# Four graph layers in one kernel: the wave products in full float32, a message product moved ahead, and all queues in a new order

## The chip, the cores and the metric

The kernel runs on one core of a Trainium2 chip. The metric is the device time of one execution in microseconds (us). Before the change the median of three runs is 1272.57 us (1272.54 to 1275.96).

## What is computed

128 graphs of 128 nodes, with 128 features per node, pass through four layers. Each layer normalises its input, works on it with the graph's adjacency matrix, and adds the result. Cut to what matters:

```python
h   = layernorm(x)
# layer 0
h1  = relu(bn(conv1(h)));  conv = bn(conv2(h1))      # conv2: 17 taps over the nodes, pad 8
s   = h @ w_se.T;          A = exp(-dist(s, s)) * adj
msg = relu(h @ w_msg.T + b_msg);   nmp = A @ msg
gru = GRUCell([relu(conv + h), nmp], h);             x1 = x + gru
# layer 1
h   = relu(layernorm(x1)); norm = rowsum(adj) ** -0.5
hom = (adj @ (h @ theta * norm)) * norm;   het = h @ W_h
g   = sigmoid(h @ W_t + b_t);              x2 = x1 + elu(g * hom + (1 - g) * het)
# layer 2: norms, relu, h @ W_rel and h @ W_root with adj, residual -> x3
# layer 3: layernorm, relu, (1+eps) h + adj @ h, then a 128-512-128 perceptron with rmsnorm and silu
```

## The kernel before

The work runs in groups of four graphs (`PER = 4`, `GROUPS = 32`), in three stages after some setup. Every engine has its own queue, written out by hand as a function `turn` that is called once per group. In `g = t.back(2)` the group is the one that lies two turns back, so one turn of an engine works on several groups at different depths of the pipeline. The order of the pieces inside `turn` is the order of the engine; waits on semaphores tie the engines together.

**Setup** (`table`, `make_gram`, `make_waves` and what stands beside them). The four weight transfers and the tables of sines and cosines come first, then VectorE (DVE) splits the weights into a high and a low part, and only then do TensorE (PE) and ScalarE (ACT) begin (`dve_setup, PREPARED`).

**Stage 1** (`turn1`). The 17-tap convolution is done through a transform over the nodes with 136 places: both the signal and the taps are turned into 136 waves, multiplied wave by wave, and turned back. Per group PE turns the normalised input (L452), does conv1 (L446), the waves of the taps in four calls of 136 columns from 17 partitions (L541, L568) and the waves of the signal in four calls of 136 columns (L549, L554). ACT copies them into `spectrum[P, GRAPHS, LENGTH]` and `filters[P, P, LENGTH]`, with the wave as the innermost axis.

**Stage 2** (`turn2`, 34 steps of four waves). ACT gathers the four waves out of both arrays and rounds them to the fast float32 format (fp32r): `ws_hi` L796, `xs_hi` L797, and the sine part with its sign turned, L798. DVE makes the low parts (L1095, L1098), GpSimd (POOL) turns the sign of one of them (L1379). PE does each product in three fp32r calls, high by high, high by low, low by high (`wave_products`, 12 calls per step, L498 to L502). ACT and DVE copy half of the result each into `y_out`, and SyncE (SP) stores it to `y_dram`.

**Stage 3** (`turn3`, 32 groups and 5 turns more to drain). The rest of layer 0 and layers 1 to 3. Three helpers carry the products:

```python
def per_graph(out, lhs, rhs, ...):      # 4 calls in full float32, 128 columns each
def split_product(out, name, ...):      # 3 calls in fp32r, 512 columns each
def two_products(out, hi, lo, ...):     # 2 graphs, 3 fp32r calls of 256 columns each
```

The names that the prediction speaks of: `message` (PE L446 `bank<-weights,h`, DVE L1311, ACT L929), the row sums of the adjacency (ACT L927, four instructions that also accumulate), `h1n` (DVE L1273, four instructions of 128x128) and its turn on PE (L452), `square` (DVE L1280), `h2nn` (DVE L1286, four instructions of 128x128), the low parts `h1_lo` (DVE L1297) and `h2_col_lo` (DVE L1330), the `two_products` for theta and W_h (`hom_het`) and for W_rel and W_root (`rel_root`), and on POOL the power of the degree sums (L1440), `h0_lo` (L1444), `adj_eps` (L1447) and `x2_h2` (L1423). The final addition that gives `result` is DVE L1303.

Of the kernel before, what the change touches and what calls it, by code (L numbers as in the profile page):

```python
# [36 lines left out]
PREPARED = 7  # L37
# [4 lines left out]
STEPS = WAVES // 2  # L42
MAGIC = 1.5 * 2.0 ** 23
# [20 lines left out]
SPLIT, SPLIT_WIDE = places([("conv1", P), ("se", 96), ("ih", 2 * 3 * P), ("hh", 3 * P), ("W1", HID)])  # L64
# [41 lines left out]

def turns(turn, of, last):
    for n in range(of + last):
        turn(Turn(n, of))


def graph_layers(nc, d_x, d_adj, d_adj_rows, d_weights, d_split, d_columns, d_rows, d_taps, d_h0, d_y, d_out):
    with ExitStack() as ctx:
# [16 lines left out]
        hom_het_hi = sb("hom_het_hi", [P, 2 * P], F32R)  # L130
        hom_het_lo = sb("hom_het_lo", [P, 2 * P], F32R)
        rel_root_hi = sb("rel_root_hi", [P, 2 * P], F32R)
        rel_root_lo = sb("rel_root_lo", [P, 2 * P], F32R)
# [10 lines left out]
        bn_bias = sb("bn_bias", [P, 2])  # L144
        norm2_bias = sb("norm2_bias", [P, PER])
# [6 lines left out]
        hidden_n = sb("hidden_n", [P, PER, P])  # L152
# [29 lines left out]
        tap_waves = sb("tap_waves", [P, LENGTH])  # L182
        waves = sb("waves", [P, P])
        waves_rest = sb("waves_rest", [LENGTH - P, P])
        nodes = sb("nodes", [P, 2])

# [7 lines left out]
        with ExitStack() as made_first:  # L194
            tables = early(made_first, "tables", [P, 6, 2, WAVES + 1])
            times, angle, square_angle, turn_count, sine, cosine = (tables[:, n, :, :] for n in range(6))
            waves_out = early(made_first, "waves_out", [P, LENGTH])


        with ExitStack() as both:  # L200
            spectrum = early(both, "spectrum", [P, GRAPHS, LENGTH])
            filters = early(both, "filters", [P, P, LENGTH])
            with ExitStack() as one:
                x_first, h_first = early_ring(one, "x_first", 3), early_ring(one, "h_first", 3)
                h0n, c1n = early(one, "h0n", [P, PER, P]), early_ring(one, "c1n", 2)
                taps = early_ring(one, "taps", 3, [TAPS, PER, P])
            with ExitStack() as two:
                y_out = early_ring(two, "y_out", 3)
                xs_hi, xs_lo = early_ring(two, "xs_hi", 3, dtype=F32R), early_ring(two, "xs_lo", 3, dtype=F32R)
                ws_hi, ws_lo = early_ring(two, "ws_hi", 3, [P, 2, 3, P], F32R), early_ring(two, "ws_lo", 3, [P, 2, 3, P], F32R)  # L210
# [13 lines left out]
        message = ring("message", 2)  # L224
# [17 lines left out]
        h1_hi = sb("h1_hi", [P, PER, P], F32R)  # L242
        h1_lo = sb("h1_lo", [P, PER, P], F32R)
        adj_rows = sb("adj_rows", [P, PER, P])
        row_sum = sb("row_sum", [P, PER])
# [10 lines left out]
        h2_col_hi = sb("h2_col_hi", [P, PER, P], F32R)  # L256
        h2_col_lo = sb("h2_col_lo", [P, PER, P], F32R)
        rel = sb("rel", [P, PER, P])
        h2_col = rel
# [7 lines left out]
        weights_raw = perceptron[:, 0:SPLIT_WIDE]  # L267
        halves = perceptron[:, :].rearrange("p (k b n) -> p k b n", k=2 * CHUNKS, b=PER)
        square, agg = halves[:, 0, :, :], halves[:, 1, :, :]
        w1_turned = x1  # L270
# [27 lines left out]
        rows_loaded = signal("rows_loaded")  # L298
# [4 lines left out]
        c1_summed, c1_ready, spectrum_0_done = signal("c1_summed"), signal("c1_ready"), signal("spectrum_0_done")  # L303
# [1199 lines left out]
```

## Time and profile before

| | |
|---|---|
| median of the runs | 1272.57 us (1272.54 to 1275.96) |
| the profiled execution | 1273.05 us, of which its span is 1271.3 us |
| PE busy | 1131.6 us (89%), 7512 instructions |
| DVE busy | 1124.3 us (88%), 3102 instructions |
| ACT busy | 990.7 us (78%) |
| POOL busy | 663.1 us (52%) |
| mean granted TensorE clock | 0.97 of full speed |
| moved by DMA | 81.02 MB, 64 GB/s over the span |

The busy shares are means over three stages whose limits differ, so the stages are to be read apart. The full float32 calls of PE leave two records each in the trace (four calls show as x8), an fp32r call leaves one. The durations of PE records overlap; what one costs is the distance between starts.

### The profile page before, as it was taken

The page shows a single profiled execution, that of the slowest core. Times are in us where ns is not written, and L with a number is a line of the kernel's source. Part 1 is how long each engine was busy: PE and PEld are TensorE (multiplying, and loading weights), DVE is VectorE, ACT ScalarE, POOL GpSimd, SP SyncE. Part 2 cuts the span into 40 slices and gives each one's busy share as a digit, 9 for nine tenths or more (in the row PEclk, how much of TensorE's full clock was granted, in tenths as well). Part 3 has the DMA queues.
Part 4 walks back from the last instruction along what each step waited for, and adds up shares of the span by engine and source line. Part 5 has one row for each costly group of instructions (what it writes and reads, how often), then busy time and mean ns, then how long its engine had stood idle before and what let it go on. Part 6 is the DMA issues. An engine that isn't in the chain of part 4 may idle for free.

```text
span 1271.3 us, 22776 instructions
## 1 busy us (share of the span) xinstructions
PE 1131.6 (89%) x7512; PEld 991.3 (78%) x7512; DVE 1124.3 (88%) x3102; ACT 990.7 (78%) x2222; POOL 663.1 (52%) x685
## 2 busy tenths in 40 slices
PE   3999955568799999999999999999999999999876
PEld 3888855457688888888888888888888888888765
DVE  5677778835899999999999999999999999999974
ACT  1466699955688888888888887888888888888664
POOL 1233255522466555555666666656555566665542
PEclk9799989979999999999999999999999999999987
DMA  2344423251111111122212111111112221210000
GB/s 98 100 146 148 137 59 92 85 156 50 44 43 51 52 51 52 51 58 74 63 51 60 51 51 51 52 51 52 51 51 62 69 65 52 59 43 26 9 17 17
DMA packets 56596, 81.02 MB, mean 64 GB/s; under 512 B 5120, under 2 KB 22528, under 8 KB 56480
## 3 DMA queue, kind: packets, MB, share of 16 engines
q1 hardware_dynamic: 56480, 79.58, 20.4%
q8 instruction: 60, 0.98, 0.3%
q14 instruction: 56, 0.46, 0.1%
HBM read 53.87 MB, written 25.69 MB: 63 GB/s over the span
## 4 chain that ended last, share of the span: by engine, by line
DVE 43%; PE 19%; ACT 18%; POOL 11%; issue 7%; DMA 1%; SPq 0%; DVEq 0%; POOLq 0%; ACTq 0%
PE bank L446 8%; DVE h2nn L1286 5%; ACT xs_hi L797 4%; POOL masked L1415 4%; ACT h L899 4%; DVE hom L1340 3%; DVE h1n L1273 3%; POOL norm_scale L1430 3%; POOL x_h L1423 2%; PE bank L452 2%; DVE norm_stats L1154 2%; PE bank L568 2%; DVE candidate L1165 2%; PE bank L541 2%; DVE mix L1116 2%
## 5 line engine op out<-in xcount | busy, mean ns | idle before, releaser
L446 PE MATMUL bank<-weights,silu 128*128 128x128 f32 x1024 | 142.5, 285 | 7.1 <-DVE silu L1177 6.3
L446 PEld LDWEIGHTS bank<-weights,silu 128*128 128x128 f32 x1024 | 131.1, 198 | 15.4 <-issue 7.8
L1392 POOL TENSOR_TENSOR perceptron<-perceptron,rms_wide 128x512 f32<-128x512 f32 x32 | 47.2, 1475 | 107.2 <-ACT perceptron L842 107.2
L1286 DVE TENSOR_SCALAR h2nn<-h,norm2b_moments,norm2b_scale 128x128 f32<-128x128 f32 x128 | 97.5, 822 | 0.2 <-POOL norm2b_scale L1437 0.2
L933 ACT ACTIVATE h<-bank 128x512 f32<-128x512 f32 x32 | 19.1, 597 | 99.4 <-PE bank L452 99.4
L1397 POOL TENSOR_SCALAR norm_scale<-norm_moments 128x4 f32<-128x4 f32 x32 | 14.7, 461 | 136.5 <-DVE norm_moments L1172 136.5
L446 PEld LDWEIGHTS bank<-weights,h 128*128 128x128 f32 x512 | 64.6, 197 | 26.3 <-issue 25.1
L446 PE MATMUL bank<-weights,h 128*128 128x128 f32 x512 | 72.0, 285 | 14.5 <-ACT perceptron L886 9.7
L1379 POOL TENSOR_SCALAR ws_lo<-ws_lo 128x256 fp32r<-128x256 f32 x34 | 55.3, 1625 | 53.5 <-DVE ws_lo L1095 53.5
L1452 POOL TENSOR_TENSOR x_b<-x,rows 128x512 f32<-128x512 f32 x32 | 41.5, 1297 | 70.2 <-DVE result L1303 70.2
L498 PE MATMUL bank<-ws_hi,xs_hi 128*128 128x256 f32 x134 | 41.2, 307 | 40.7 <-POOL ws_lo L1379 39.4
L1415 POOL TENSOR_TENSOR masked<-masked,adj 128x512 f32<-128x512 f32 x32 | 55.8, 1744 | 28.7 <-ACT masked L905 28.7
L498 PEld LDWEIGHTS bank<-ws_hi,xs_hi 128*128 128x128 f32 x134 | 26.2, 196 | 46.3 <-DVE xs_lo L1098 46.1
L1370 POOL TENSOR_SCALAR norm_scale<-norm_moments 128x4 f32<-128x4 f32 x32 | 7.3, 228 | 98.4 <-DVE norm_moments L1071 98.4
L1403 POOL TENSOR_TENSOR h_less_n<-h,candidate 128x512 f32<-128x512 f32 x32 | 41.0, 1281 | 30.8 <-ACT candidate L877 30.8
L910 ACT ACTIVATE h<-x,norm_bias,norm_scale 128x128 f32<-128x128 f32 x128 | 52.6, 487 | 4.0 <-DVE norm_bias L1222 4.0
L1095 DVE TENSOR_TENSOR ws_lo<-filters,ws_hi 128x512 fp32r<-128x512 f32 x34 | 39.6, 1165 | 18.0 <-ACT ws_hi L796 18.0
L463 PE MATMUL bank<-h_hi,weights_hi 128*128 128x512 f32 (+1 forms) x128 | 54.5, 425 | 1.2 <-DVE hom L1340 0.7
L1062 DVE TENSOR_SCALAR h0n<-x_first,norm_moments,norm_scale 128x128 f32<-128x128 f32 x128 | 35.7, 341 | 22.3 <-PE bank L452 21.7
L797 ACT ACTIVATE xs_hi<-spectrum 128x512 fp32r<-128x512 f32 x34 | 55.0, 1618 | 0.0
L899 ACT ACTIVATE h<-x,norm_bias,norm_scale 128x128 f32<-128x128 f32 x128 | 52.5, 484 | 1.2 <-DVE norm_bias L1197 1.2
L796 ACT ACTIVATE ws_hi<-filters 128x512 fp32r<-128x512 f32 x34 | 53.1, 1562 | 0.2 <-ACT spectrum L775 0.2
(279 smaller groups left out, 4685.4 us busy)
## 6 DMA issues: line engine op xcount, KB each, us to landing
y_dram<-y_out SPq DMA_DIRECT2D x34, 256.0 KB, 2.3
x_first<-in_x_dram SPq DMA_DIRECT2D x32, 256.0 KB, 2.9
h_dram<-h_first SPq DMA_DIRECT2D x32, 256.0 KB, 4.7
h<-h_dram SPq DMA_DIRECT2D x32, 256.0 KB, 2.7
adj<-in_adj_dram SPq DMA_DIRECT2D x32, 256.0 KB, 2.8
x_in<-in_x_dram SPq DMA_DIRECT2D x32, 256.0 KB, 3.3
adj_rows<-in_adj_rows_dram SPq DMA_DIRECT2D x32, 256.0 KB, 4.0
y_main<-y_dram SPq DMA_DIRECT2D x32, 256.0 KB, 4.2
```

Source lines behind the costliest of these rows:

```text
L446: last = pe.matmul(out[:, b, :], lhs(b), rhs(b), start=start and b == 0, stop=stop, skip_group_check=True)
L463: pe.matmul(out, a_hi, hi, start=start, stop=False, skip_group_check=True)
L498: pe.matmul(tile, x_hi[:, wave, :], w_hi[:, q, blocks, :], start=(q == 0 and wave == cosines), stop=False, skip_group_check=True)
L796: act.activation(ws_hi[g % 3][:, :, 0:2, :], filters[:, :, 4 * g.n:4 * g.n + 4].rearrange("p o (q s) -> p q s o", s=2), ACT.Copy).then_inc ...
L797: act.activation(xs_hi[g % 3][:, :, :], spectrum[:, :, 4 * g.n:4 * g.n + 4].rearrange("p g c -> p c g"), ACT.Copy).then_inc(xs_hi_ready, 1)
L899: last = act.activation(h3[:, b, :], x3[:, b, :], ACT.Relu, bias=norm3_bias[:, b:b + 1], scale=norm3.scale[:, b:b + 1])
L910: last = act.activation(h2[:, b, :], x2[:, b, :], ACT.Relu, bias=norm2_bias[:, b:b + 1], scale=norm2.scale[:, b:b + 1])
L1286: last = dve.tensor_scalar(h2nn[:, b, :], h2[:, b, :], norm2b.moments[:, b, 0:1], norm2b.scale[:, b:b + 1], ALU.subtract, ALU.mult)
L1379: pool.tensor_scalar(ws_lo[g % 3][:, :, 2, :], ws_lo[g % 3][:, :, 0, :].bitcast(F32), -1.0, None, ALU.mult).then_inc(minus_lo_ready, 1)
L1392: pool.tensor_tensor(hidden[3][:, :, :], hidden[3][:, :, :], rms_wide[:, :, :], ALU.mult).then_inc(scaled_3_ready, 1)
L1415: pool.tensor_tensor(masked[:, :, :], masked[:, :, :], adj[g % 4][:, :, :], ALU.mult).then_inc(masked_ready, 1)
L1452: pool.tensor_tensor(x3_b2[:, :, :], x3[:, :, :], row("out"), ALU.add)
```

## The change

1. The wave products take full float32 operands: two calls of 256 columns in place of six, so 4 per step in place of 12. `xs_hi`, `xs_lo`, `ws_hi`, `ws_lo` are gone, and with them their five conversions. `spectrum` becomes `[P, LENGTH, GRAPHS]` and `filters` `[P, LENGTH + PER, P]`: a wave is now one row of 128 places that PE reads directly, and the copy out of PSUM in stage 1 writes each element 512 bytes from the one before it (`spectrum`), or four elements together (`filters`). What remains in stage 2 for ACT is a copy of 128x256 with the sign turned and the whole `y_out` copy of 128x512.
2. The taps lie in four blocks of 32 partitions, so that two calls of 272 columns give four places of the filter at once.
3. `message` is computed in stage 1 (PE, DVE and ACT one piece each per group), stored to a new `message_dram`, and loaded in stage 3.
4. The row sums move to stage 2, as one DVE reduction per step (34 steps) from `adj_rows`, which is loaded there.
5. `two_products` in stage 3 takes full float32 operands: 2 calls of 256 columns in place of 6. `h1_hi`, `h1_lo`, `h2_col_hi`, `h2_col_lo` are gone.
6. `h2nn` moves from DVE to ACT, with a small DVE instruction for its bias.
7. Much of the setup moves into the turns of stages 1 and 2 (the weights' split in four pieces, the scaling of W2, the Gram matrix, the inverse waves).
8. Every queue of stage 3 gets a new order.

```diff
-            def two_products(out, hi, lo, weights_hi, weights_lo, first):
+            def two_products(out, tile, two_weights, first):
                 for b in range(2):
-                    last = parts_product(out[:, 2 * b:2 * b + 2, :], hi[:, first + b, :], lo[:, first + b, :],
-                                         weights_hi[:, :], weights_lo[:, :], start=(b == 0), stop=(b == 1))
+                    last = pe.matmul(out[:, 2 * b:2 * b + 2, :], tile[:, first + b, :], two_weights, start=(b == 0), stop=(b == 1),
+                                     skip_group_check=True)
...
+            def wave_products(out, x_waves, g):
...
+                    tile = out[:, 2 * q:2 * q + 2, :]
+                    pe.matmul(tile, x_waves[:, 2 * q, :], filters[:, cosines:minus_sines + 1:minus_sines - cosines, :], start=(q == 0),
+                              stop=False, skip_group_check=True)
+                    last = pe.matmul(tile, x_waves[:, 2 * q + 1, :], filters[:, sines:cosines + 1, :], start=False, stop=True,
+                                     skip_group_check=True)
...
-                    act.activation(ws_hi[g % 3][:, :, 0:2, :], filters[:, :, 4 * g.n:4 * g.n + 4].rearrange("p o (q s) -> p q s o", s=2), ACT.Copy).then_inc(ws_hi_ready, 1)
-                    act.activation(xs_hi[g % 3][:, :, :], spectrum[:, :, 4 * g.n:4 * g.n + 4].rearrange("p g c -> p c g"), ACT.Copy).then_inc(xs_hi_ready, 1)
...
+                    act.activation(filters[:, minus_place(g):minus_place(g) + 2, :], filters[:, 4 * g.n:4 * g.n + 4:2, :], ACT.Copy, scale=-1.0).then_inc(minus_ready, 1)
...
-                    act.activation(spectrum[:, PER * g.n + 2:PER * g.n + 4, :], two_graphs(bank[4]), ACT.Copy).then_inc(spectrum_1_ready, 1)
+                    act.activation(spectrum[:, :, PER * g.n + 2:PER * g.n + 4].rearrange("p c g -> p g c"), two_graphs(bank[2]), ACT.Copy).then_inc(spectrum_ready, 1)
...
+                    pe.matmul(four_places(bank[1]), taps[g % 3][:, :], tap_waves[:, 1 * WAVES:2 * WAVES, :], start=True, stop=True).then_inc(filters_done, 1)
...
+                    per_graph(bank[0], lambda b: h_first[g % 3][:, b, :], lambda b: weight("msg")).then_inc(message_done, 1)
...
+                    sp.dma_start(d_message[:, g.n, :, :], told[g % 2][:, :, :]).then_inc(m_stored[g % 2], 16)
...
+                    sp.dma_start(adj_rows[g % 3][:, :, :], d_adj_rows[:, min(g.n, GROUPS - 1), :, :]).then_inc(rows_loaded[g % 3], 16)
...
+                    dve.tensor_reduce(row_sums[:, PER * g.n:PER * (g.n + 1)], adj_rows[g % 3][:, :, :], mybir.AxisListType.X, ALU.add).then_inc(rows_summed, 1)
...
+                        last = act.activation(h2nn[:, b, :], h2[:, b, :], ACT.Identity, bias=norm2b_bias[:, b:b + 1],
+                                              scale=norm2b.scale[:, b:b + 1])
```

**Where it moves instructions.** First ACT in the steady part of stage 2 (`ws_hi`, `xs_hi` are the gathered waves, `bank` is PSUM). Before:

```order
L796 ACTIVATE ws_hi<-filters 128x2x256
L797 ACTIVATE xs_hi<-spectrum 128x512
L798 ACTIVATE ws_hi<-filters 128x2x128
L803 ACTIVATE y_out<-bank 128x256
L796 ACTIVATE ws_hi<-filters 128x2x256
```

and with the change:

```order
L809 ACTIVATE filters<-filters 128x256
L817 ACTIVATE y_out<-bank 128x512
L809 ACTIVATE filters<-filters 128x256
L817 ACTIVATE y_out<-bank 128x512
L809 ACTIVATE filters<-filters 128x256
```

A step holds two instructions in place of four, and the largest reads PSUM.

Second, DVE in the steady part of stage 3, around `h1n` (`perceptron` is `square` here, `h` in the row of `h2nn` is h2). Before:

```order
L1256 TENSOR_TENSOR agg_lo<-bank,agg_hi 128x512
L1262 BN_AGGR norm2b_moments<-norm2b_stats 128x2 x4
L1267 SCALAR_TENSOR_TENSOR silu<-silu,perceptron 128x512
L1273 TENSOR_SCALAR h1n<-x,norm_moments,norm_scale 128x128 x4
L1280 SCALAR_TENSOR_TENSOR perceptron<-bank,twice_w_b,perceptron 128x512
L1286 TENSOR_SCALAR h2nn<-h,norm2b_moments,norm2b_scale 128x128 x4
L1292 SCALAR_TENSOR_TENSOR conv_sum<-bank,bn_scale,h_0 128x512
L1297 SCALAR_TENSOR_TENSOR h_lo<-bank,h_hi 128x512
```

and with the change:

```order
L1305 TENSOR_TENSOR agg_lo<-bank,agg_hi 128x512
L1309 SCALAR_TENSOR_TENSOR silu<-silu,perceptron 128x512
L1312 SCALAR_TENSOR_TENSOR silu<-silu,perceptron 128x512
L1318 TENSOR_SCALAR h1n<-x,norm_moments,norm_scale 128x128 x4
L1324 SCALAR_TENSOR_TENSOR perceptron<-bank,twice_w_b,perceptron 128x512
L1330 BN_STATS norm2b_stats<-h 128x6 x4
L1335 BN_AGGR norm2b_moments<-norm2b_stats 128x2 x4
L1340 SCALAR_TENSOR_TENSOR conv_sum<-bank,bn_scale,h_0 128x512
```

`h2nn` and `h_lo` (that is `h1_lo`) are gone from DVE, and `h1n` now stands behind two pieces of silu.

Third, POOL at the same place: the power that `h1n` waits for and what POOL does next (`x_h` is `x2_h2`). Before:

```order
L1423 TENSOR_TENSOR x_h<-x,h 128x512
L1428 TENSOR_SCALAR norm_scale<-norm_moments 128x4
L1430 TENSOR_TENSOR norm_scale<-norm_scale,minus_half 128x4
L1435 TENSOR_SCALAR norm2b_scale<-norm2b_moments 128x4
L1437 TENSOR_TENSOR norm2b_scale<-norm2b_scale,minus_half 128x4
L1440 TENSOR_TENSOR deg_scale<-deg_scale,minus_half 128x4
```

and with the change:

```order
L1450 TENSOR_TENSOR masked<-masked,adj 128x512
L1455 TENSOR_SCALAR norm_scale<-norm_moments 128x4
L1457 TENSOR_TENSOR norm_scale<-norm_scale,minus_half 128x4
L1458 TENSOR_TENSOR deg_scale<-deg_scale,minus_half 128x4
L1398 TENSOR_TENSOR adj_eps<-adj,eps_identity 128x512
L1401 TENSOR_TENSOR x_h<-x,h 128x512
L1404 TENSOR_SCALAR norm2b_scale<-norm2b_moments 128x4
```

Behind the power of the first norm there is now one small instruction (the degree's power), and then two of 128x512, `adj_eps` and `x2_h2`.

## Rows read from the trace of the kernel before

**Rows 1.** Busy time by stage: stretch, length, PE, PEld, DVE, ACT, POOL, PEclk, DMA share, GB/s.
```profile
0.00:23.80 23.80, 7.25 (x32) 6.68 (x32) 13.21 (x54) 2.84 (x6) 3.22 (x11) 1.00 0.35 117
23.80:160.70 136.90, 133.00 (x896) 114.36 (x896) 97.75 (x417) 79.86 (x193) 40.49 (x64) 0.93 0.40 126
160.70:265.30 104.60, 58.70 (x408) 52.96 (x408) 86.61 (x103) 101.32 (x136) 55.26 (x34) 0.97 0.29 84
...
385.80:1233.00 847.20, 807.90 (x5459) 709.39 (x5456) 825.48 (x2269) 711.82 (x1669) 502.68 (x512) 1.00 0.17 51
```
**Rows 2.** Timeline of the setup: start, duration, engine, line, instruction.
```profile
7.90 0.16 DVE L1009 TENSOR_SCALAR waves_out<-waves_in 128x2 f32<-128x2 f32 x1
...
9.88 2.06 POOL L1362 TENSOR_TENSOR bn_root<-bn_var,minus_half 128x2 f32<-128x2 f32 x1 [8.09 <-DVE half_rms L1018]
```
**Rows 3.** Timeline of PE in the steady part of stage 1.
```profile
58.66 1.05 PE L446 MATMUL bank<-conv_scaled,h_first 128*128 128x128 f32 x8
59.64 0.72 PE L568 MATMUL bank<-tap_waves,taps 17*128 17x136 f32 x4
...
62.57 1.05 PE L446 MATMUL bank<-conv_scaled,h_first 128*128 128x128 f32 x8
```
**Rows 4.** Timeline of ACT in the steady part of stage 2.
```profile
216.13 1.62 ACT L796 ACTIVATE ws_hi<-filters 128x512 fp32r<-128x512 f32 x1
217.16 1.68 ACT L797 ACTIVATE xs_hi<-spectrum 128x512 fp32r<-128x512 f32 x1
...
219.08 1.65 ACT L796 ACTIVATE ws_hi<-filters 128x512 fp32r<-128x512 f32 x1
```
**Rows 5.** Busy time in the burst of loads that opens stage 3, columns as in rows 1.
```profile
270.00:276.00 6.00, 4.46 (x17) 3.26 (x16) 0.69 (x1) 3.12 (x5) 0.91 (x1) 0.50 0.95 324
```
**Rows 6.** The line of the final addition: duration min/median/max, first and last start.
```profile
L1303 DVE TENSOR_TENSOR result<-bank,x_b x32: 673/675/692, 385.8 to 1268.1; 128x512 f32<-128x512 f32 x32
```
**Rows 7.** Timeline of PE's weight loads (PEld) over one turn of stage 3.
```profile
700.07 0.97 PEld L446 LDWEIGHTS bank<-waves,y_main 128*128 128x128 f32 x8
...
704.60 0.19 PEld L463 LDWEIGHTS bank<-agg_hi,weights_hi 128*128 128x128 f32 x1
...
705.30 1.09 PEld L446 LDWEIGHTS bank<-weights,silu 128*128 128x128 f32 x8
...
706.75 0.47 PEld L452 LDWEIGHTS bank<-identity,perceptron 128*128 128x128 f32 x4
707.18 0.97 PEld L446 LDWEIGHTS bank<-masked,message 128*128 128x128 f32 x8
708.07 0.97 PEld L446 LDWEIGHTS bank<-weights,h 128*128 128x128 f32 x8
...
710.36 0.19 PEld L463 LDWEIGHTS bank<-hom_het_hi,h_hi 128*128 128x128 f32 x1 [0.18 <-DVE h_lo L1297]
...
711.78 0.19 PEld L463 LDWEIGHTS bank<-agg_hi,weights_hi 128*128 128x128 f32 x1
...
729.56 0.97 PEld L446 LDWEIGHTS bank<-waves,y_main 128*128 128x128 f32 x8
```
**Rows 8.** Timeline of DVE in the same turn.
```profile
704.15 1.12 DVE L1273 TENSOR_SCALAR h1n<-x,norm_moments,norm_scale 128x128 f32<-128x128 f32 x4 [0.15 <-POOL norm_scale L1430]
...
705.84 3.21 DVE L1286 TENSOR_SCALAR h2nn<-h,norm2b_moments,norm2b_scale 128x128 f32<-128x128 f32 x4
708.97 0.74 DVE L1292 SCALAR_TENSOR_TENSOR conv_sum<-bank,bn_scale,h 128x512 f32<-128x512 f32 x1
...
711.43 0.67 DVE L1311 TENSOR_TENSOR message<-bank,rows 128x512 f32<-128x512 f32 x1
```
**Rows 9.** Timeline of POOL in the same turn.
```profile
705.41 1.06 POOL L1440 TENSOR_TENSOR deg_scale<-deg_scale,minus_half 128x4 f32<-128x4 f32 x1
706.39 1.28 POOL L1444 TENSOR_TENSOR h_lo<-h,h_hi 128x512 fp32r<-128x512 f32 x1
707.64 1.33 POOL L1447 TENSOR_TENSOR adj_eps<-adj,eps_identity 128x512 f32<-128x512 f32 x1
```

More of the change, by code:

```diff
@@ L695, in turn3 @@
                     pe.wait_ge(gru_steps, g.steps(2, 2))
-                    turned(bank[1], gru).then_inc(gru_turned, 1)
+                    turned(bank[5], gru).then_inc(gru_turned, 1)
+                g = t.back(5)
+                if g.real:
+                    pe.wait_ge(silu_ready, g.steps(1, 4))
+                    pe.wait_ge(hid_ready, g.steps(3, 3))
+                    per_graph(bank[6], lambda b: silu[0][:, b, :], lambda b: weight("W2", P, 0 * P), start=True, stop=False)
                 g = t.back(4)
@@ new lines, in turn3 @@
+                if g.real:
+                    pe.wait_ge(h0_lo_ready, g.upto())
+                    if g.past(2): pe.wait_ge(f_het_steps, g.steps(1, 2, 2))
+                    split_product(bank[1][0:96, :, :], "se", 0, h0_hi[g % 2][:, :, :], h0_lo[g % 2][:, :, :], width=96).then_inc(se_done, 1)
+                g = t.back(3)
+                if g.real:
+                    pe.wait_ge(h2nn_ready, g.upto())
+                    turned(bank[5], h2nn).then_inc(h2_turned, 1)
+                g = t.back(4)
@@ L951, in _ @@
+                if g.real:
+                    act.wait_ge(hidden_done, g.steps(3, 4))
+                    act.activation(hidden[1][:, :, :], bank[5][:, :, :], ACT.Identity, bias=column("h1")).then_inc(hid_ready, 1)
             turns(turn3, GROUPS, 5)
@@ L1108, in _ @@
+            turns(turn2, STEPS, 0)
+            dve.wait_ge(y_done, STEPS)
+            dve.wait_ge(y_out_ready, STEPS)
+            dve.wait_ge(rows_summed, STEPS)
+            for k in range(3): dve.wait_ge(y_stored[k], 16 * len(range(k, STEPS, 3)))
             dve.memset(left[64:96, :, :], -1.0)
@@ L1289, in turn3 @@
-                g = t.back(1)
+                    dve.wait_ge(gram_done, g.upto())
+                    dve.scalar_tensor_tensor(out=square[:, :, :], in0=bank[5][:, :, :], scalar=twice_w1_b1[:, :], in1=agg[:, :, :],
+                                             op0=ALU.add, op1=ALU.mult).then_inc(square_ready, 1)
+                g = t.back(2)
+                if g.real:
+                    dve.wait_ge(h2_ready, g.upto())
+                    for b in range(PER):
+                        last = dve.bn_stats(norm2b.stats[:, b, :], h2[:, b, :])
+                    last.then_inc(norm2b_moments_steps, 1)
+                    dve.wait_ge(norm2b_moments_steps, g.steps(1, 2))
+                    dve.sem_inc(dve_held, 1)
+                    for b in range(PER):
+                        last = dve.bn_aggr(norm2b.moments[:, b, :], norm2b.stats[:, b, :])
+                    last.then_inc(norm2b_moments_steps, 1)
@@ L1491 @@
     arrays, args = {}, []
-    for name, value in (("x", x), ("adj", adj), ("adj_rows", adj_rows), ("weights", weights), ("split", split), ("columns", columns), ("rows", rows), ("taps", taps)):
+    for name, value in (("x", x), ("adj", adj), ("adj_rows", adj_rows), ("weights", weights), ("split", split), ("columns", columns), ("rows", rows), ("taps", taps), ("conv1", conv1)):
         value = np.ascontiguousarray(value)
```

1362 lines of the change are left out of this document (654 added, 708 removed).

## The prediction

> **What bounds the kernel now.** I read the busy time by stage first, since the three stages have different limits [rows 1], then one turn of each stage in the timelines. The last addition of a group separates the filling of stage 3 from its steady part [rows 6].
>
> Setup lasts 23.8 us. In stage 1 PE is busy for 133.0 of 136.9 us [rows 1]; its turn takes 3.91 us, from one conv1 to the next, and a pair of tap calls 0.66 us [rows 3]. In stage 2 ACT is busy for 101.3 of 104.6 us [rows 1]: a step takes 2.95 us, and a gathering copy of 512 elements holds ACT for 1.03 us [rows 4]. In stage 3 a turn takes 29.49 us [rows 7]. There DVE is busy for 825.5 of 847.2 us, PE for 807.9, ACT for 711.8, POOL for 502.7 [rows 1]. DVE is the bound, and PE is close behind. PE's cost per turn comes from the distances between starts [rows 7]: four full float32 calls of 128 columns take 0.89 us, a product of three fp32r calls 0.70, four turning calls 0.43, and the twelve fp32r calls of 256 columns 1.42, so 0.118 each. A turn holds 13 of the first, 15 of the second, 5 of the third and 24 of the last calls: 11.6 + 10.5 + 2.2 + 2.8 = 27.1 us of 29.5. The first result stands at 385.8 us and the last at 1268.1 [rows 6], 31 intervals in 882.3 us; the filling before it takes 120.5 us from 265.3.
>
> **Setup.** Before, PE waits for all weights, for POOL's power (2.06 us, from 9.88 us) and for DVE's splitting. Now only the tables, the small batch-norm columns and the tap blocks stand ahead of stage 1. The tables end at 8.1 us [rows 2]; four tiny instructions come on top, and the power starts earlier, beside the tables. Four small ACT copies and the first table load follow. I put the start at 11.5 us, between 9.5 and 15: **12 us less**. What was moved lands on DVE and ACT in stage 1, where both have room (97.8 and 79.9 us busy of 136.9 [rows 1]), and on PE in stage 2.
>
> **Stage 1.** PE gains four full float32 calls of 128 columns for the message, 0.89 us [rows 7]. The taps took two pairs of calls, 1.3 us in all [rows 3]; they become two calls of 272 columns. Four calls of 128 columns, 512 columns together, take 0.89, so 544 take 0.93. That gives 3.91 + 0.89 - 0.38 = 4.4 us at the most, and about 4.1 if the surcharges around the small tap calls go with them; I take 4.3. Over 32 groups that is **12 us more**, 6 to 16; the 12 us by which the stage is longer than 32 turns, its filling and a lower granted clock in its beginning (mean 0.93 [rows 1]), I leave as they are. DVE gains one addition of 0.67 us (as in rows 8) and stays under 4 us. ACT gains one Relu, and its two spectrum copies now write one element per 512 bytes. No row shows such a write. The nearest rows are the reads with a stride, which take 1.03 us for 512 elements [rows 4] where a copy without gaps would take about half. With doubled writes ACT has some 3.3 us per turn and hides behind PE. If a write cost four times as much, ACT would have 4.4 us, and the stage 3 us more. The message store adds 256 KB per group: about 0.83 MB per 4.3 us is 195 GB/s, under the 324 GB/s at a DMA share of 0.95 of the burst [rows 5].
>
> **Stage 2.** The gathering copies (2 x 1.03 us), DVE's subtractions and POOL's negation vanish. ACT keeps a copy of 256 and one of 512 elements, about 1 us. PE needs four calls of 256 columns in full float32. No row shows that width. It is bounded below by the three fp32r calls that one of them replaces, 3 x 0.118 = 0.35 us, and above by proportion to 128 columns, 0.89 / 4 x 2 = 0.44 us. I take 0.44, since only that is the same number format: 1.78 us per step. A step now moves 512 KB, the row block in and `y_out` back; at the burst's 324 GB/s that is 1.62 us, and at the stores' rate of 84 GB/s for a share of 0.29, 290 GB/s [rows 1], 1.8 us. So PE and DMA meet. I take 1.9 us per step, 1.8 to 2.4: 34 steps are 65 us. In SP's queue the load of a row block stands ahead of the store of the step before and waits for the reduction three steps back; that is one DVE instruction of some 0.7 us, so it holds nothing up. The Gram matrix and inverse waves add 4 us on PE, the ends 3: 72 in place of 104.6, **32 us less**, 15 to 36.
>
> **Stage 3.** PE loses the message (0.89) and exchanges 24 fp32r calls (2.8) for 8 full ones (3.5): 27.1 - 0.9 + 0.7 = 26.9, with an unequal call or two 27.0. DVE loses `h2nn`, which holds it for 3.13 us from 705.84 to 708.97 [rows 8], and three instructions of 0.60 us (message, `h1_lo`, `h2_col_lo`): 29.1 - 4.9 = 24.2. In SP's queue the load of the message takes the place of the rows', so the traffic stays at a DMA share of 0.17 [rows 1]. ACT loses the row sums, the message and two extra copies and gains `h2nn`; it stays under 25. **So PE becomes the bound at 27.0 us**, if nothing keeps it waiting.
>
> One place does. I followed PE's new order from the start of a turn. The turning of `h1n` stands behind dist, gru turned, silu, agg, silu, a split product, nmp, two split products and silu: 6 x 0.89 + 0.43 + 3 x 0.70 = 7.9 us. `h1n` needs gru turned (1.3 us), the addition to x, one product beside it, the statistics, then POOL's addition and power: ready at about 5.2 us. DVE still has `agg_lo` and two silu pieces ahead of it and arrives at about 6.2 us. Alone, `h1n` takes 1.12 us [rows 8] and would be in time, at 7.3. But the same kind of work, `h2nn`, took 3.21 us while POOL ran the degree's power, `h0_lo` and `adj_eps` of 1.28 and 1.33 us, and it ended as `adj_eps` ended [rows 8, 9]. In the new order POOL starts `adj_eps` at 6.2 us and `x2_h2` behind it, so `h1n` may end at 8.7 to 9.3 us, and with `square` behind it PE would wait for up to 1.9 us per turn. `h1n` with half of that is my forecast: a turn of **28.2 us**, 27.6 to 28.7. The 31 intervals shrink by 882.3 x (1 - 28.2/29.49) = 39 us and the filling by 5: **44 us less**.
>
> The rule for this is in the Trainium skill, "SBUF — State Buffer", on the shared port pair: a DVE instruction in a mode of two ports and a GpSimd instruction exclude each other for the whole of an instruction, and the second to come blocks. By that rule the full delay of 1.9 us would come each turn; the trace agrees for `h2nn`, 3.21 us against 1.12 for `h1n`.
>
> **Sum.** 1273.05 - 12 + 12 - 32 - 44 = **1197 us**. The profiled execution is 0.5 us above the median, which changes nothing here. About 0.3% is what a measurement of this kernel can tell from no change.
>
> **The rivals.**
> - *The lock holds in full.* `h1n` is blocked by both POOL instructions in every turn, the turn takes 28.9 us, and the total is 1197 + 0.7 x 30 = 1219 us. For it speaks `h2nn` [rows 8, 9]; against it, that POOL may run a little earlier or later than I followed it, and one DVE instruction can slip in between two of POOL's. It is what the rule of the Trainium skill above would give.
> - *Nothing stalls.* PE keeps its 27.0 us, as DVE before kept 29.1 of 29.49: 1197 - 1.2 x 34 = 1156 us.
> - *The turn stays as long as it was.* Single buffers and the in-order queues of ACT and POOL hold it at 29.5 us in place of DVE. Then 44 us are not won: 1241 us. The old order had PE waiting for 2.4 us a turn without harm, so longer chains can be there unseen.
> - *DMA bounds stage 2.* A landing of `y_out` or of the rows that takes 2.9 us per step keeps the stage as long as before: 1231 us. The burst rate [rows 5] speaks against it.
> - *The full float32 call of 256 columns is dear*, on the other side. 136 wave calls and 256 calls of `two_products` depend on my 0.44 us. Each 0.1 us more costs 136 x 0.1 + 256 x 0.1 = 39 us, so from 0.64 us on the change is slower; at twice the price, 0.88 us, stage 2 has 3.5 us a step and the turn 30.6 or more with no stall, and the total is above 1320 us. Against it: the 128-column calls cost in proportion to their columns.
>
> **Chances.** Forecast 0.48; the full lock 0.20; nothing stalls 0.12; the turn unchanged 0.09; DMA 0.07; the dear call 0.04, of which 0.03 slower and 0.01 within 0.3%. So faster by more than 0.3% has 0.96, within it 0.01, slower 0.03. The forecast's own range, from the bounds of its terms, is 1175 to 1215 us. For 8 in 10 the range takes in the full lock, DMA and most of the unchanged turn above, and part of the stall-free case below: 1160 to 1240 us.
>
> **What would show it.** Stage 1 should start near 11.5 us and have turns of 4.3 us with PE busy. Stage 2 should have steps of 1.9 us, with the wave calls 0.44 us apart and a DMA share above 0.8. In stage 3 PE should be the engine without idle time except before the turning of `h1n`, where it waits for DVE; DVE should have more than 2 us idle a turn. `h1n` should take clearly more than 1.12 us for its four instructions and end with `adj_eps` or `x2_h2`. The prediction is wrong in its core if DVE or ACT still fills the turn, if wave calls lie more than 0.5 us apart, or if PE's longest waits in stage 3 stand elsewhere.

## The result and the profile after

The change makes the kernel faster: median 1170.67 us (1166.5 to 1172.15, 4 runs) against 1273.74 us (1272.54 to 1275.96, 4 runs), ratio 0.918 with a 95% interval of 0.916 to 0.921. The prediction was 1197 us, with 1160 to 1240 as its range. The profiled execution took 1166.5 us, with a span of 1164.0.

The busy time by stage of the changed kernel, cut as in [rows 1] into setup, stage 1, stage 2, the filling of stage 3 and its steady part:

```profile
core 0: us, PE busy (x) PEld busy (x) DVE busy (x) ACT busy (x) POOL busy (x), PEclk, DMA share, GB/s
0.00:12.20 12.20, 0.66 (x2) 0.29 (x3) 9.36 (x48) 3.32 (x6) 3.00 (x14) 1.00 0.25 66
12.20:152.10 139.90, 134.51 (x1024) 126.94 (x1024) 112.50 (x454) 105.96 (x229) 39.88 (x63) 0.99 0.63 206
152.10:214.00 61.90, 61.85 (x302) 54.54 (x302) 22.58 (x36) 31.09 (x72) 0.00 (x0) 1.00 0.90 273
214.00:326.60 112.60, 95.39 (x530) 80.74 (x531) 72.03 (x216) 72.73 (x146) 53.48 (x57) 0.89 0.24 78
353.00:1135.00 782.00, 762.89 (x4872) 669.40 (x4870) 705.07 (x2029) 669.00 (x1444) 503.08 (x498) 1.00 0.17 53
```

Setup ends at 12.2 us in place of 23.8. Stage 1 takes 139.9 us in place of 136.9, stage 2 61.9 in place of 104.6. In both PE is busy almost throughout, and in stage 2 the DMA share is 0.90. In steady stage 3 PE is busy for 97.6% of the time and DVE for 90%; in [rows 1] DVE had 97%. So PE has taken DVE's place as the bound.

Stage 1 on PE: message, conv1 and the two wide tap calls, then the next message. The columns are start, duration, engine, line and operation.

```profile
60.70 1.05 PE L447 MATMUL bank<-weights,h_first 128*128 128x128 f32 x8
61.59 1.06 PE L447 MATMUL bank<-conv_scaled,h_first 128*128 128x128 f32 x8
...
62.91 0.62 PE L552 MATMUL bank<-tap_waves,taps 128*128 128x272 f32 x2
63.38 0.62 PE L554 MATMUL bank<-tap_waves,taps 128*128 128x272 f32 x2
...
64.76 1.05 PE L447 MATMUL bank<-weights,h_first 128*128 128x128 f32 x8
```

The turn is 4.06 us, 60.70 to 64.76, against 3.91 in [rows 3]. A tap call of 272 columns costs 0.46 us. In stage 2, PE's rows of one step:

```profile
195.24 0.60 PE L497 MATMUL bank<-filters,spectrum 128*128 128x256 f32 x2
195.67 0.59 PE L495 MATMUL bank<-filters,spectrum 128*128 128x256 f32 x2
196.10 0.59 PE L497 MATMUL bank<-filters,spectrum 128*128 128x256 f32 x2
196.53 0.59 PE L495 MATMUL bank<-filters,spectrum 128*128 128x256 f32 x2
196.96 0.60 PE L497 MATMUL bank<-filters,spectrum 128*128 128x256 f32 x2
```

The wave calls start 0.43 us apart, and a step takes 1.72 us against 2.95 in [rows 4]. Now the result of stage 3, all 32 in one row, and one turn around the place where the prediction expected PE to wait. First PE, then SP's issue of the message, then DVE's `h1n` with the moments of norm1 that it needs, and POOL's work ahead of it and beside it:

```profile
L1166 DVE TENSOR_TENSOR result<-bank,x_b x32: 676/679/692, 326.6 to 1160.9; 128x512 f32<-128x512 f32 x32
```

```profile
622.28 0.48 PE L464 MATMUL bank<-h_hi,weights_hi 128*128 128x512 f32 x1
...
623.97 1.16 PE L447 MATMUL bank<-masked,message 128*128 128x128 f32 x8 [0.74 <-DMA message<-message_dram]
```

```profile
618.50 0.43 SPq L393 DMA_DIRECT2D message<-message_dram  x1
```

```profile
622.17 0.38 DVE L1295 BATCH_NORM_AGGREGATE norm_moments<-norm_stats 128x2 f32<-128x6 f32 x4
...
624.61 1.11 DVE L1318 TENSOR_SCALAR h1n<-x,norm_moments,norm_scale 128x128 f32<-128x128 f32 x4
```

```profile
623.03 0.23 POOL L1455 TENSOR_SCALAR norm_scale<-norm_moments 128x4 f32<-128x4 f32 x1 [0.65 <-DVE norm_moments L1295]
623.34 1.04 POOL L1457 TENSOR_TENSOR norm_scale<-norm_scale,minus_half 128x4 f32<-128x4 f32 x1
624.35 1.20 POOL L1458 TENSOR_TENSOR deg_scale<-deg_scale,minus_half 128x4 f32<-128x4 f32 x1
625.52 1.34 POOL L1398 TENSOR_TENSOR adj_eps<-adj,eps_identity 128x512 f32<-128x512 f32 x1
```

The first result stands at 326.6 and the last at 1160.9 us, so the 31 intervals take 834.3 us against 882.3 in [rows 6]. Two neighbouring results in the steady part are 26.9 to 28.9 us apart, most of them 27.7 to 28.3; the 24 intervals from 353.84 to 1024.36 us have a mean of 27.94, against 29.49 in [rows 7]. The rows show two things. `h1n` takes its plain 1.11 us: POOL runs the small power of the degree beside it, from 624.35 to 625.55, and `adj_eps` starts in the last 0.2 us of it. And PE waits at another place, ahead of `nmp`: 0.74 us in PE's row, for the message, which SP issued at 618.50 as the last of seven transfers. PE's queue of weight loads puts 17.0 us in 23 waits on that message over steady stage 3.

### The profile page after: what moved, and what is told of

Its sections match the earlier page's. It is cut to its first block, busy times and chain, and to the rows that moved or that the text cites. A ratio compares the mean times of both kernels' runs of the same rounds, so it can differ in the third digit from the quotient of the medians.

```text
span 1164.0 us, 21048 instructions
## 1 busy us (share of the span) xinstructions
PE 1099.1 (94%) x6992; PEld 970.9 (83%) x6992; DVE 957.2 (82%) x2876; ACT 917.4 (79%) x1970; POOL 622.3 (53%) x652
## 4 chain that ended last, share of the span: by engine, by line
PE 66%; ACT 10%; DMA 9%; DVE 6%; SPq 3%; POOL 2%; issue 2%; POOLq 0%; DVEq 0%; ACTq 0%
PE bank L447 23%; DMA message<-message_dram 8%; PE bank L476 8%; PE bank L464 6%; PE bank L466 6%; PE bank L465 6%; PE bank L453 5%; PE bank L497 2%; PE bank L495 2%; POOL h_less_n L1431 1%; PE bank L552 1%; PE bank L554 1%; PE bank L559 1%; PE bank L564 1%; DVE norm2b_bias L1156 1%
## 5 line engine op out<-in xcount | busy, mean ns | idle before, releaser
L1414 POOL TENSOR_TENSOR h_lo<-h,h_hi 128x512 fp32r<-128x512 f32 x32 | 43.1, 1348 | 76.2 <-ACT h_hi L852 76.2
L476 PE MATMUL bank<-weights,h_col 128*128 128x256 f32 x256 | 62.5, 388 | 0.5 <-ACT h_col L921 0.5
L476 PE MATMUL bank<-weights,h 128*128 128x256 f32 x256 | 60.9, 381 | 1.8 <-ACT h L884 1.8
L907 ACT ACTIVATE h2nn<-h,norm2b_bias,norm2b_scale 128x128 f32<-128x128 f32 x128 | 52.7, 483 | 11.8 <-DVE norm2b_bias L1156 11.8
L476 PEld LDWEIGHTS bank<-weights,h_col 128*128 128x128 f32 x256 | 48.8, 193 | 10.8 <-ACT h_col L921 3.4
L447 PEld LDWEIGHTS bank<-masked,message 128*128 128x128 f32 x256 | 33.8, 204 | 25.5 <-DMA message<-message_dram 24.5
L464 PE MATMUL bank<-agg_hi,weights_hi 128*128 128x512 f32 x128 | 53.6, 419 | 0.0
L447 PE MATMUL bank<-masked,message 128*128 128x128 f32 x256 | 39.2, 300 | 13.9 <-DMA message<-message_dram 13.7
L465 PE MATMUL bank<-h_lo,weights_hi 128*128 128x512 f32 (+1 forms) x128 | 51.2, 400 | 0.0
L466 PE MATMUL bank<-h_hi,weights_lo 128*128 128x512 f32 (+1 forms) x128 | 51.0, 398 | 0.0
```

The source lines that it names most:

```text
L447: last = pe.matmul(out[:, b, :], lhs(b), rhs(b), start=start and b == 0, stop=stop, skip_group_check=True)
L464: pe.matmul(out, a_hi, hi, start=start, stop=False, skip_group_check=True)
L465: pe.matmul(out, a_hi, lo, start=False, stop=False, skip_group_check=True)
L466: return pe.matmul(out, a_lo, hi, start=False, stop=stop, skip_group_check=True)
L476: last = pe.matmul(out[:, 2 * b:2 * b + 2, :], tile[:, first + b, :], two_weights, start=(b == 0), stop=(b == 1), skip_group_check=True)
L907: last = act.activation(h2nn[:, b, :], h2[:, b, :], ACT.Identity, bias=norm2b_bias[:, b:b + 1], scale=norm2b.scale[:, b:b + 1])
```

## The experiments

All are against the changed kernel unless said otherwise; its steady turn is 27.94 us in the mean. `a_msg_early` and `b_h2nn_act` were run four times and `a_best` five; every other time below is that of a single run, where the changed kernel's own four lie between 1166.5 and 1172.15 us.

**1. The message one turn earlier** (`a_msg_early`). In SP's queue for stage 3:

```diff
-                g = t.back(3)
+                g = t.back(2)
                 ...
                     sp.dma_start(message[g % 3][:, :, :], d_message[:, g.n, :, :])...
```

> The changed kernel with one edit: in stage 3 the load of the message stands one turn earlier in SP's queue. Theory (message landing): in the changed kernel PE waits 0.6 to 1.0 us a turn ahead of nmp, because the message is issued last of seven transfers and only in the turn in which it is used. With the load a turn ahead that wait is gone, the steady turn goes from 27.8 to 27.1 us and the whole from 1169 to about 1147 us (0.90 of the time before). Rival 1 (masked product): the wait is really for POOL's masked product; then the wait stays at 0.6 us or more and the whole within 3 us of 1169. Rival 2 (port lock): PE arrives 0.7 us earlier at the turning of h1n and now waits there; then the whole is 1160 to 1169 us and the waits name h1n.

Measured: 1153.3 us, ratio to the kernel before 0.905 (0.902 to 0.909). Successive results are 27.24 us apart in all steady turns but two, which take 27.69, and PE's wait for the message is gone; none for `h1n` has come in its place. The theory holds: the wait was the landing of a transfer that was issued in the turn in which it was used. The measured 27.24 us is also the price of PE's work with almost no wait in it; 0.24 us of it are weight loads that wait for `rel` (6.7 us in 28 waits).

**2. POOL's large instructions beside `h1n`** (`a_lock`). A semaphore between the addition and the power of the degree was added, and the power moved:

```diff
@@ POOL, turn3
+                    pool.wait_ge(deg_added, g.upto())
+                    pool.tensor_tensor(deg_scale, deg_scale, minus_half, ALU.pow)
                     pool.wait_ge(norm1_moments_steps, g.steps(2, 2))
                     ...                                  # norm1: addition and power
-                    pool.tensor_tensor(deg_scale, deg_scale, minus_half, ALU.pow)
```

> The changed kernel with POOL's power of the degree moved ahead of norm1's addition, so that adj_eps (1.34 us) and x2_h2 (1.27 us) follow norm1's power at once and run beside h1n on DVE. Theory (the predicted lock was real and only out of place): h1n takes 2.4 to 3.2 us instead of 1.11 and ends with adj_eps or x2_h2, PE waits about 1 to 1.5 us a turn ahead of the turning of h1n, and the steady turn is 28.5 to 29.3 us, the whole 1190 to 1212 us. Rival (no lock for this pair, h2nn in the kernel before was long for another reason): h1n keeps 1.1 us and the whole stays within 5 us of 1169.

Measured: 1222.96 us, a turn of 29.40. DVE, POOL and PE of one turn:

```profile
624.24 3.05 DVE L1319 TENSOR_SCALAR h1n<-x,norm_moments,norm_scale 128x128 f32<-128x128 f32 x4 [0.33 <-POOL norm_scale L1460]
```

```profile
624.18 1.29 POOL L1399 TENSOR_TENSOR adj_eps<-adj,eps_identity 128x512 f32<-128x512 f32 x1
625.43 1.27 POOL L1402 TENSOR_TENSOR x_h<-x,h 128x512 f32<-128x512 f32 x1
```

```profile
627.35 0.66 PE L454 MATMUL bank<-identity,h1n 128*128 128x128 f32 x4 [1.07 <-DVE h1n L1319]
```

`h1n` takes 3.05 us for the work that took 1.11. It ends 0.6 us behind `x2_h2` (`x_h` in POOL's row), and PE waits 1.07 us. The lock that the prediction counted is real, and of the size of the 3.21 us in [rows 8]. The total is 11 us above the theory's range: the turn is just above it, and the first result moved from 326.6 to 337.3 us, which I hadn't counted. By the Trainium skill, "SBUF — State Buffer", section "Who interferes with whom", DVE and GpSimd share a port pair, and the loser is blocked for the whole of the other's instruction. For the two instructions of 128x512 the trace agrees, 3.05 us against 1.11. For the degree's power of 128x4 it does not: in the changed kernel that power starts 0.3 us ahead of `h1n` and runs beside it for most of its time, and `h1n` keeps its 1.11 us.

**3. Only one large instruction beside `h1n`** (`a_lock_one`). As experiment 4 below, with `x2_h2` moved behind `norm2b`'s power.

> As the run with the early message and the moved power, but x2_h2 stands behind norm2b's power in POOL's order, so that only adj_eps (1.3 us) follows norm1's power at once. Theory (each POOL instruction blocks DVE for its own length, and a DVE instruction can slip in between): h1n takes 2.1 to 2.3 us in place of 3.05 and ends about 1 us behind adj_eps, PE's pause ahead of the turning of h1n falls from 1.9 to about 1.0 us, the turn is 28.3 to 28.6 us, and since the pause is short the granted clock stays at 1.00 in every turn; the whole is 1185 to 1197 us. Rival (the block lasts until POOL is idle, or h1n is slow for another reason): h1n stays near 3 us and the turn at 29.4 or, with the lower clock, 31.0 us.

Measured: 1220.08 us, a turn of 29.34. The same three engines:

```profile
621.72 2.08 DVE L1319 TENSOR_SCALAR h1n<-x,norm_moments,norm_scale 128x128 f32<-128x128 f32 x4 [0.33 <-POOL norm_scale L1460]
```

```profile
621.66 1.29 POOL L1399 TENSOR_TENSOR adj_eps<-adj,eps_identity 128x512 f32<-128x512 f32 x1
...
627.29 1.28 POOL L1407 TENSOR_TENSOR x_h<-x,h 128x512 f32<-128x512 f32 x1
```

```profile
623.86 0.66 PE L454 MATMUL bank<-identity,h1n 128*128 128x128 f32 x4 [0.76 <-DVE h1n L1319]
...
630.12 0.65 PE L459 MATMUL bank<-identity,rms_scale 128*128 128x128 f32 x4 [0.53 <-POOL rms_scale L1411]
```

`h1n` now takes 2.08 us and PE's pause there is 1.0 us (23.9 us in 24 waits of the weight loads), as the theory said. The time is not: by moving `x2_h2` I put 1.3 us ahead of the root of the mean square in POOL's queue, and PE now waits 0.69 us a turn for that (16.6 us in 23 turns) and 0.35 for `h0_lo` (8.1 in 23). A delay taken from one place in an in-order queue came back at the next two.

**4. Both edits, early message and full lock** (`a_lock_msg`).

> Both edits together: the message loaded one turn earlier, and POOL's power of the degree ahead of norm1's addition. Theory: the chain from the turning of gru to the turning of h1n sets the place of PE's wait, so the message's wait was time that PE would have spent waiting for h1n. The turn is that of the run with the moved power alone, within 0.3 us, and the whole within 10 us of it. Rival: the two waits are independent and add up; then the turn is 0.7 us shorter than with the moved power alone and the whole about 20 us less.

Measured: 1241.88 us, above both guesses. Of the first 23 steady turns ten take 31.0 to 31.1 us and eleven 29.4, as with the lock alone. Both kinds have the same pause of 1.9 us ahead of `h1n`'s turning. One turn of each kind, and PE's product of `h` with the wide weights (eight records) behind the pause in each:

```profile
579.70:610.80 31.10, 29.38 (x180) 25.87 (x179) 26.17 (x75) 24.43 (x53) 17.93 (x18) 0.95 0.16 52
821.40:850.80 29.40, 27.68 (x180) 24.37 (x179) 26.04 (x75) 24.29 (x53) 18.40 (x19) 1.00 0.16 55
```

```profile
607.03 2.68 PE L477 MATMUL bank<-weights,h 128*128 128x256 f32 x8
```

```profile
847.84 1.89 PE L477 MATMUL bank<-weights,h 128*128 128x256 f32 x8
```

In the long turn the granted clock is 0.95 in the mean, and 0.50, that is 1.2 GHz, from 606 to 608 us; the product that takes 1.89 us at full clock is spread over 2.68. So the pause of 1.9 us in one piece, which ended at 604.1, was followed by a stretch at the lower of the clock's two levels, and that cost another 1.65 us. In experiment 2 PE waited about as long in a turn, in two pieces of 0.7 and 1.4 us, and in experiment 3 in pieces of 1.0 and 0.7; there the granted clock was 1.00 in every steady turn. Two of their turns were longer by 1 us, but at full clock; the same two turns are longer by 0.45 us in experiment 1, which has no such pause, so the clock does not make them long, and their cause is open. The first half of the theory, that the message's wait is hidden behind the lock, holds in the turns at full clock: 29.38 against 29.40.

**5. `h2nn` alone** in the kernel before (`b_h2nn_act`), and **undone** in the changed one (`a_h2nn_dve`). DVE's four instructions become one for the bias, and ACT gets the four:

```diff
-                        last = dve.tensor_scalar(h2nn[:, b, :], h2[:, b, :], norm2b.moments[:, b, 0:1],
-                                                 norm2b.scale[:, b:b + 1], ALU.subtract, ALU.mult)
+                    dve.scalar_tensor_tensor(out=norm2b_bias, in0=norm2b.moments[:, :, 0], scalar=-1.0, ...)
@@ ACT
+                        last = act.activation(h2nn[:, b, :], h2[:, b, :], ACT.Identity, bias=norm2b_bias[:, b:b + 1],
+                                              scale=norm2b.scale[:, b:b + 1])
```

> The kernel before with one part of the change: h2nn computed by ACT (four instructions, 1.65 us) and its bias by DVE (0.16 us), in place of four instructions of DVE that took 3.21 us. Theory (DVE bounded stage 3 and PE is next): the steady turn goes from 29.5 to 27.5 to 28.0 us, since PE needs 27.1 and waits a little, and the whole from 1273 to about 1227 us (0.964). Rival (the order of ACT and the chains hold the turn): the turn stays above 29 us and the whole above 1258 us (0.988).

> The changed kernel with h2nn computed by DVE again (four instructions) and not by ACT; a wait on f_het for PE keeps the bank safe. Theory (PE bounds stage 3 at 27.2 us of work, and DVE has some 2.5 us to spare): DVE's busy time a turn rises by 1 to 2.2 us, and the steady turn stays between 27.7 and 28.2 us, the whole between 1165 and 1185 us. Rival (DVE is the bound again, as it was in the kernel before): h2nn meets h0_lo on POOL and the turn is above 28.5 us, the whole above 1192 us.

Measured: in the kernel before, 1246.23 us (ratio 0.980, 0.976 to 0.983) and a turn of 28.54 in place of 29.49. In the changed kernel, 1194.21 us and a turn of 28.5 to 29.2, 28.69 in the mean of 24. Steady windows of both, the first `b_h2nn_act`, the second `a_h2nn_dve`:

```profile
400.00:1180.00 780.00, 764.75 (x5242) 679.92 (x5240) 707.38 (x2081) 707.98 (x1711) 479.10 (x492) 1.00 0.18 54
```

```profile
400.00:1100.00 700.00, 687.24 (x4338) 592.63 (x4337) 645.44 (x1867) 550.33 (x1172) 446.75 (x443) 1.00 0.17 56
```

Both totals lie outside my theory's range, and in `a_h2nn_dve` the rival's number is met without its reason: DVE is busy for 92% and isn't the bound. There `h2nn` holds DVE for 1.68 us just ahead of what ACT and PE need next. The wait for the message stays (13.4 us in 19 waits of the weight loads), and PE waits longer at three other places: `h2_col` (14.2 us in 24 waits, 1.6 in the changed kernel), `rel` (10.6, against 6.9) and the gate's sum (6.0, against none). So the move of `h2nn` is worth 0.75 to 0.95 us a turn in either order, about half or more of the 1.55 us won; no run separates the parts of the change that make up the rest. In `b_h2nn_act` DVE has room (91%), but PE's loads still wait 1.6 us a turn in the old order; a part of that may come from my placement of `h2nn` ahead of `h1` on ACT, with which DVE waited 2.0 us a turn for `h1_hi`.

**6. What bounds stage 2** (`a_rows_few`, `a_rows_twice`). The first keeps three of the loads of row blocks, the second adds a second block per step, into spare tiles:

```diff
-   sp.dma_start(adj_rows[g % 3], ...)
+   if g.n < 3: sp.dma_start(adj_rows[g % 3], ...)                       # a_rows_few
+   sp.dma_start(spare[g % 3], ...).then_inc(rows_loaded[g % 3], 16)     # a_rows_twice, added
```

> The changed kernel with only three of stage 2's 34 loads of row blocks, so its row sums, and with them its output, are not the reference's; the reductions all stay. Theory (PE bounds stage 2, four calls of 0.43 us a step): the step stays 1.73 us and the stage within 1 us of 63, though the DMA share falls from 0.97 to about 0.5. Rival (DMA bounds it): the step falls below 1.6 us.

> The changed kernel with a second row block loaded in each step of stage 2 into a spare tile, so 768 KB a step in place of 512. Theory (DMA is full at about 300 to 325 GB/s, and at 512 KB a step just below PE's 1.73 us): DMA takes over, a step takes 2.4 to 2.6 us and stage 2 about 25 us more than 63. Rival (DMA has room left at a share of 0.97): the step stays below 2.1 us.

The same 40 us of stage 2, in the changed kernel, with few rows, and with twice the rows:

```profile
165.00:205.00 40.00, 40.00 (x187) 35.22 (x186) 15.42 (x25) 21.02 (x48) 0.00 (x0) 1.00 0.98 300
```

```profile
165.00:205.00 40.00, 40.00 (x187) 35.22 (x186) 13.68 (x24) 21.02 (x48) 0.00 (x0) 1.00 0.53 151
```

```profile
165.00:205.00 40.00, 38.55 (x163) 29.31 (x162) 13.36 (x22) 17.80 (x41) 0.00 (x0) 1.00 1.08 371
```

With half the traffic PE's rows keep their distance of 0.43 us, and the wave calls end at 214.1 us, as in the changed kernel at 214.0: PE bounds the stage. With 768 KB a step PE has its first idle time, and the last wave call ends at 222.0, 8 us later and not 25. DMA moved 371 GB/s at a share of 1.08. So the 300 GB/s at a share of 0.98 weren't the limit for which I had taken them. The totals, 1174.42 and 1174.45 us, lie 4 us above 1170.67 in both, and nothing is read from them: two steady turns of the changed kernel's stage 3 can differ by 1.9 us.

**7. The write with gaps** (`a_spectrum_flat`). The spectrum's two copies write without gaps:

```diff
-   act.activation(spectrum[:, :, PER * g.n + 2:PER * g.n + 4].rearrange("p c g -> p g c"), two_graphs(bank[2]), ACT.Copy)
+   flat = spectrum[:, :, :].rearrange("p c g -> p (c g)")
+   act.activation(flat[:, 272 * (2 * g.n + 1):272 * (2 * g.n + 2)]..., two_graphs(bank[2]), ACT.Copy)
```

> The changed kernel with the spectrum written without gaps when it leaves PSUM, in a wrong order, so that its output is not the reference's. Theory (the write of one element per 512 bytes costs ACT 0.2 us a copy and nothing of the time): the two copies take 0.40 to 0.45 us each in place of 0.64, the turn of stage 1 stays 4.07 us, and the whole within 3 us of 1169. Rival (ACT holds PE up in stage 1): the turn falls below 3.95 us and the whole by 4 us or more.

The same copy on ACT in the changed kernel and in this one:

```profile
64.50 0.65 ACT L798 ACTIVATE spectrum<-bank 128x272 f32<-128x272 f32 x1
```

```profile
64.53 0.40 ACT L798 ACTIVATE spectrum<-bank 128x272 f32<-128x272 f32 x1
```

0.64 or 0.65 us against 0.40, and PE's turn of stage 1 stays 4.07 us (conv1 at 61.62, 65.69 and 69.75 us). The time of 1177.77 us lies above the theory's 3 us around 1169, and not below as the rival would have it; PE's largest waits in it are again those for the message, and why it is 7 us slower stays open. The write with gaps costs ACT 0.24 us a copy, and stage 1 is no shorter without it.

**8. The version that beats both** (`a_best`). The early message, and in stage 1 the loads of `rows`, `weights` and `weights_raw` right behind the second x block:

```diff
@@ SP, turn1
-                    if g.n == 2:
-                        ...
-                    if g.n == 4: sp.dma_start(weights_raw[:, :], d_split)...
                     if g.past(3): sp.wait_ge(h0n_ready, g.upto(3))
                     sp.dma_start(x_first[g % 3][:, :, :], d_x[:, g.n, :, :])...
+                    if g.n == 1:
+                        sp.dma_start(rows[:, :, :], ...), (weights[:, :], ...), (weights_raw[:, :], ...)
```

> The changed kernel with two edits: the message loaded one turn earlier in stage 3, and in stage 1 the loads of rows, weights and the split weights issued right behind the second x block, at about 4 us, and not ahead of the third and fifth. Theory: with the early message alone the third x block arrived at 22 us, behind 0.9 MB of weights that were issued at 15 us, and DVE waited 7.5 us for it; now it is issued at about 15 us with nothing ahead of it and lands at 18, stage 1 ends 4 to 8 us earlier, stages 2 and 3 are unchanged, and the whole is 1143 to 1150 us (0.899 of the kernel before, against 0.905). Rival (another chain fills stage 1's beginning, or the 1.8 MB delay the tap and x blocks at 4 us): stage 1 ends within 1 us of where it did, and the whole is 1150 to 1156 us.

Measured: 1147.3 us (1145.78 to 1150.35), ratio to the kernel before 0.901 (0.899 to 0.902), so 2% faster than the change. DVE's longest wait in 10 to 30 us, with the early message alone and with both edits:

```profile
DVE norm_stats L1104 <- DMA x_first<-in_x_dram: 7.5, 1, 7.5
```

```profile
DVE norm_stats L1104 <- DMA x_first<-in_x_dram: 2.9, 1, 2.9
```

The first wave call of stage 2 moves from 154.91 to 148.21 us; in the changed kernel and the seven others above that share its stage 1 it comes at 153.4 to 154.9. The turns of stage 3 stay at 27.23. The theory holds. The granted clock from 12 to 60 us reads 1.00 with both edits, 0.93 with the early message alone and 0.96 in the changed kernel, so a part of the 7 us can be the clock and not the wait alone; no run separates them.

## Why the prediction was nearly right

The sum predicted 76 us less and 107 came, against the same profiled execution. By stages, from the windows above and [rows 1, 6]:

| term | predicted | measured |
|---|---|---|
| setup | -12 | -11.6 |
| stage 1 | +12 | +3.0 |
| stage 2 | -32 | -42.7 |
| stage 3 with its filling | -44 | -56.0 |

**The bound of stage 3: right.** PE follows DVE, DVE has 2.7 us idle a turn (705.1 busy of 782.0), and PE's work came to 27.24 us where the prediction counted 27.0. The rival without stalls was priced at 1156 us, and the run nearly without them took 1153, but that nearness is luck: the rival's sum has stages 1 and 2 some 19 us too long, and its stage 3 too short by about as much.

**The step that failed is the place of the lock on `h1n`.** "`h1n` with half of that is my forecast" rested on `h1n` meeting `adj_eps` from 6.2 us of the turn on: norm1's power ready at 5.2, and the degree's power behind it. POOL reached `adj_eps` at 7.3 us, counted from the start of dist at 618.25. DVE's moments were done at 622.55, which is 4.3 us; POOL took them up 0.5 us later, and its addition and power ended at 6.1 us and not at 5.2. The degree's power then took 1.2 us, and DVE had begun `h1n` at 6.4 us, near the 6.2 of the prediction. Experiments 2 and 3 show that the mechanism and its price were right (1.11, 2.08 and 3.05 us beside none, one and two large POOL instructions), and that the one small instruction ahead of `adj_eps` kept the lock away once POOL was a microsecond late. So the forecast put a stall of 1.2 us where none was. What PE waits for instead, 0.7 us a turn for the message, I had not seen: I read the order of SP's queue for traffic, and not for the turn in which a load is issued. The turn adds up as 28.2 - 1.2 + 0.24 + 0.70 = 27.94 us, so two errors nearly cancelled, and the number looks better than the step behind it. What stage 3 gave beyond the forecast, 12 us, is 9 us in the 31 intervals between results (48 in place of 39) and 3 us in the filling (8 in place of 5). By its own words the prediction was wrong at this point, as "PE's longest waits in stage 3 stand elsewhere".

**Stage 2: right in its bound, off by 10 us in its sizes.** The call of 256 columns has the price taken from its number format, 0.43 us against 0.44. The step was put at 1.9 us for a meeting with DMA, and took 1.72: 6 us over 34 steps. The rate of the burst [rows 5] was read as DMA's ceiling, which experiment 6 refutes. The ends of the stage, put at 3 us, cost almost nothing.

**Stage 1: the turn at the low end.** 4.07 us in place of 4.3 is 7 us of the 9 missed: the surcharges around the small tap calls did go with them, and I had kept most of them. The remaining 2 us lie in the beginning of the stage, which I left as it was. Before, PE's clock was granted at 0.93 in the mean of the stage [rows 1], now at 0.99; against that stands the wait of DVE for the third x block, 7.5 us. Experiment 8 changes both at once, and no run separates the two.

**The rivals.** The measured time lies between the forecast and the rival in which nothing stalls, and below the forecast's own range of 1175 to 1215 us. Added up at their ends, the bounds of its terms give about 1167 to 1237 us, so that range was narrower than its terms. The turn that stays, the stage bounded by DMA and the dear call are all excluded by rows. The full lock, had it stood in place, would have cost what experiments 2 and 4 show: a turn of 29.4 us, not the 28.9 that I gave it, and more where the clock falls. Its total was 1223 us; that my 1219 is near it is luck, since stages 1 and 2 were shorter than in my sum, and 1197 + 0.7 x 30 is 1218.

## What to carry to other kernels

A lock between DVE and POOL is a matter of one microsecond's position. Follow the chain ahead of it on both engines, the time between one engine's end and the other's start included, before you place it, and expect a neighbour's move to switch it on. When the bound moves to PE, read for each of its inputs in which turn the load is issued, not only how much is loaded: here one number in SP's queue was worth 17 us. A busy share of DMA near 1 isn't a ceiling by itself; take the ceiling from a run that asks for more.

## What the runs showed of the hardware

- DMA moved 371 GB/s at a share of 1.08 over 40 us, where the changed kernel had 300 GB/s at 0.98.
- ACT's write from PSUM with one element per 512 bytes took 0.64 us for 272 elements a partition, and 0.40 without gaps. Written in groups of four elements, as `filters` is, it took 0.39 to 0.45.
- A pause of PE of 1.9 us in one piece was followed in ten turns of 23 by a stretch at the lower clock, which cost 1.65 us; with two shorter pauses in a turn, 0.7 us and 1.0 to 1.4, the granted clock stayed at 1.00 in every steady turn. Turns with the same pause differed, and what decides between them stays open.
- POOL's power of 128x4, which takes 1.04 us for the norms, did not lengthen `h1n` on DVE (1.11 us), though it began first and ran beside it; it took 1.20 us itself in the turn shown. Instructions of 128x512 on POOL did lengthen it, to 2.08 and 3.05 us.
- DVE's `elu_pos`, with two inputs in SBUF, took 1.65 us at 608.75 beside a POOL multiplication in the changed kernel, where its like takes 0.68. By the Trainium skill, "SBUF — State Buffer", section "Who interferes with whom", a DVE instruction with two SBUF inputs contends with a GpSimd instruction that reads SBUF; the trace agrees, 1.65 us against 0.68.
